# Class-token products in float32 column groups, and the panels and row loads moved around them

## The chip, the cores and the metric

The kernel runs as one program on the 8 cores of one Trainium2 chip, each core with 4 of the 32 images. The metric is the device time in microseconds (us) of the slowest core. Engines are named as in the profile: PE (matmul) with PEld (its weight load), DVE (vector), ACT (scalar), POOL (GpSimd) and SP, whose queue issues nearly all DMAs. A line such as L1318 is a line of the kernel before.

## The reference, cut to what matters

```python
h = _L0_tok_ref(log_dt, Lambda, x, 1024)             # 128 tokens of 1024 values per image
h = concatenate([broadcast(cls_tok), h], axis=1)     # one class token ahead of them
h = h + attention(layernorm(h), wq, wk, wv, wo)      # 32 heads of 32, 8 key/value heads
h = h + layernorm(h) @ sum(alphas * bases).T         # weights of +-1 times alpha, 4 terms
```

Attention is causal with a chunk mask. The class token is the same in all images, so its key row and its value row (256 values each) are computed once per core. They are subtracted from the other tokens' keys and values, and the class column enters the softmax apart.

## The kernel before, in words

The program has two parts. The **prelude** makes the tokens in 16 steps. In a step POOL makes B2 and G2 (L416, L417), DVE makes B1 and G (L676 to L680), PE multiplies them (L718), ACT evicts the product (L493), SP stores it to x_tok in DRAM (L336). Four steps are a quarter of every image's tokens. As rows of a 128x1024 tile, a quarter is loaded back (load_rows, L99), normalised and turned by PE, so that the token matrix stands transposed as a high part (th) and a low part (tl), two float32r halves.

- Tile 0 holds the class token, tiles 1 and 2 the first and second quarter. They are normalised on ACT: sums at L507, squares at L515, POOL's power for the reciprocal root at L404, the scaling at L524. PE turns them at L737, ACT makes the high part at L487, DVE the low part at L663. START, SQUARE, NORM, RSTD, TURN_AFTER, HIGH_AFTER, LOW_AFTER and SPLIT_AFTER give the steps after which each engine has these pieces in its program. ROWS_AFTER gives the step after whose store SP issues a quarter's load; load_rows first waits for the stores of all steps of that quarter and of the ones before.
- Tiles 3 and 4 (the third and fourth quarter; `("x", 2)` and `("x", 3)` in the schedule) go to xn and are normalised by DVE in the second part: statistics (L1177 to L1182), POOL's power (L1043), scaling (L1194), then PE's transposes (L1352), ACT's high part (L1115), DVE's low part (L1251).

The **transformer** follows one list, SEQ, made by schedule(). Every engine walks this list in the same order and takes from it what is its own, so an entry that waits holds up all that the same engine has behind it. Weights come in panels of 1 MB (0 values, 1 keys, 2 to 5 queries, 6 to 9 output, 10 to 13 feed-forward) into two buffers, stage[0] and stage[1]. ACT makes a panel's high part ("split"), DVE or POOL its low part ("low"), and SP loads the panel after next when the low part is done (L1009). A product of two such pairs is three passes (high·high, high·low, low·high; function three, L1318).

The entries around the change are: "ck" and "cv", the class token's key and value rows, each three(...) with the class column broadcast to 128 columns as the stationary side; "ckt" and "cvt", their transposes; "kp", the products of both key blocks for the first two quarters; "k", the same for the last two; "q" and "v", the query products per 128 outputs and the value products per image. The first part of the list reads:

```python
s = [("ns", 2), ("n", 2), ("ns", 3), ("ck",), ("kp", 0), ("n", 3)] + x(2) + [("kp", 1)] + x(3) + [("split", 2)]
s += [("cv",), ("ckt",), ("cvt",), ("low", 2), ("k", 0), ("split", 3), ("k", 1), ("q", 0), ("low", 3), ("q", 1)]
s += [("split", 4), ("q", 2), ("low", 4), ("q", 3), ("v", 0), ("v", 1)]
```

The first scores ("sc", L1412) come next. They need all four query products of the first head group, rotated by DVE (L1204, L1205) and POOL (L1091, L1094). Results go to PSUM banks in turn, and a product waits until DVE has taken what the bank held: v 1 has the bank of q 3.

Of the kernel before, what the change touches and what calls it, by code (L numbers as in the profile page):

```python
# [8 lines left out]
F32 = mybir.dt.float32  # L9
F32R = mybir.dt.float32r  # L10
BF16 = mybir.dt.bfloat16
ALU = mybir.AluOpType
# [3 lines left out]
P = 128  # L16
# [31 lines left out]
XK = 3  # L48
# [53 lines left out]
def prelude(nc, mem, io, block, scope):  # L102
# [8 lines left out]
    SQUARE, NORM, RSTD = 1, 2, 5  # L111
    TURN_AFTER = (8, 11, STEPS - 1)
    HIGH_AFTER = (8, 12, STEPS - 1)
    LOW_AFTER = 11
# [3 lines left out]
    SPLIT_AFTER = (9, 5)  # L118
    CHUNK_AFTER = {2: LATE, 5: LATE + 1}
    STORE_AFTER = {1: 2, 6: 3}  # L120
    ROWS_AFTER = {4: 0, 9: 1, 12: 2}
    A_QUARTERS = {1: 1, 4: 2, 7: 3}
    with ExitStack() as ctx:
# [59 lines left out]
        rows = [mem["xn"][0]] + [wfs[t % 2][:].rearrange("p i n -> p (i n)")[:, 0:D] for t in range(2)]  # L183
# [76 lines left out]
            multiplied, evicted, low_ready, turned, key_low)  # L260

        def tile_parts(t, half):

            i = slice(4 * half, 4 * half + 4)
            if t == 0:
                return mem["ch"][:, i, :], mem["cl"][:, i, :], pX[half][:, 0:4 * CW].rearrange("p (i c) -> p i c", i=4)
            return (quarter_columns(mem["th"], i, t - 1), quarter_columns(mem["tl"], i, t - 1),
                    pX[half].rearrange("p (i h b) -> p i b h", i=4, b=NB))
# [32 lines left out]
        def _(sp):  # L301
# [46 lines left out]
        def _(pool):  # L348
# [8 lines left out]
            G_.memset(mem["minus_half"][:], -0.5).then_inc(half_ready, 1)  # L357
            for c in range(NBASE):
                load_bases(c)
# [46 lines left out]
            for i in range(STEPS):  # L406
# [7 lines left out]
                if i % (STEPS // A_CUTS) == 0:  # L414
# [5 lines left out]
            pool.wait_ge(mem["split_high"], 2)  # L420
            pool.wait_ge(key_low, 1)
            G_.tensor_tensor(mem["w0"][:, 1].rearrange("p i n -> p (i n)"), mem["stage"][0][:],
                             mem["w0"][:, 0].rearrange("p i n -> p (i n)").bitcast(F32),
                             ALU.subtract).then_inc(mem["split_low"], 2)

        @block.scalar
        def _(act):
# [55 lines left out]
            def high_parts(t):  # L483
                for half in range(2):
                    act.wait_ge(turned, 2 * t + half + 1)
                    high, _, source = tile_parts(t, half)
                    nc.scalar.activation(high, source, ACT.Copy).then_inc(high_ready, 1)  # L487

            for i in range(STEPS):
# [29 lines left out]
                for t in after(i, NORM):  # L519
# [18 lines left out]
        def _(dve):  # L538
# [126 lines left out]
            for i in range(STEPS):  # L665
                if i == LOW_AFTER:
                    low_parts(0)
# [12 lines left out]
                V.tensor_tensor(G[u], pG[:], G2[u], ALU.add).then_inc(g_ready, 1)  # L680
            dve.wait_ge(mem["split_high"], 1)
# [3 lines left out]
            low_parts(1)  # L685
# [3 lines left out]
        def _(pe):  # L689
# [17 lines left out]
            for i in range(STEPS):  # L707
# [16 lines left out]
                if i in TURN_AFTER:  # L724
# [5 lines left out]
                    for half in range(2):  # L730

                        need(pe, low_ready, 2 * (t - 1) + half + 1)
# [22 lines left out]
ITEMS = ("x", "cv", "cvt", "ck", "ckt", "v", "k", "q", "o", "oc", "y", "f", "fc")  # L755


def schedule():
# [13 lines left out]
    s = [("ns", 2), ("n", 2), ("ns", 3), ("ck",), ("kp", 0), ("n", 3)] + x(2) + [("kp", 1)] + x(3) + [("split", 2)]  # L772
    s += [("cv",), ("ckt",), ("cvt",), ("low", 2), ("k", 0), ("split", 3), ("k", 1), ("q", 0), ("low", 3), ("q", 1)]
# [61 lines left out]
def banks_of(seq):  # L835
# [3 lines left out]
    for i, step in enumerate(seq):  # L839
        if step[0] in ITEMS:  # L840
            if step[0] == "k":

                bank[step], before[step] = 4 + step[1], None
                continue
            turn = (turn + 1) % (2 if i in attention else 4)
# [13 lines left out]
def panel_of(step):  # L859

    kind = step[0]
    first = {"cv": V_PANEL, "v": V_PANEL, "ck": K_PANEL, "k": K_PANEL, "q": Q_PANEL, "o": O_PANEL, "f": F_PANEL, "fc": F_PANEL}
# [5 lines left out]
def transformer(nc, mem, io, block):  # L868
# [16 lines left out]
    with ExitStack() as ctx:  # L885
# [31 lines left out]
        pt = [sb(f"pt{j}", [P, 4 * T]) for j in range(4)]  # L917
        ob = sb("ob", [P, 4 * T])
# [7 lines left out]
        vrow, krow = mem["last_tokens"][:, 0:KVW], mem["last_tokens"][:, KVW:2 * KVW]  # L926
# [6 lines left out]
        item_banks = pI + pS  # L933
# [32 lines left out]
        stored = sem("stored")  # L966

# [34 lines left out]
        def _(sp):  # L1002
            load_rows(sp, mem, io, range(STEPS - 1, STEPS), xn[1], mem["rows_loaded"][1])
            for n in range(2, PANELS):

                sp.wait_ge(split_low, n - 1)
                need(sp, sum_ready, min(n - 2, F_PANEL - 1) - O_PANEL + 1)
                src = io["panels"][n] if n < F_PANEL else io["wf"][n - F_PANEL].rearrange("p i n -> p (i n)")
                sp.dma_start(stage[n % 2][:], src).then_inc(panel_loaded[n % 2], 16)  # L1009
# [20 lines left out]
        def _(pool):  # L1030
            pool.wait_ge(const_loaded, 48)
            for k in range(XK):
                pool.wait_ge(mem["tok_stored"][k], 16 * len(range(k, STEPS, XK)))
            pool.wait_ge(mem["rows_turned"], 6)
            for t in pr:
# [481 lines left out]
```

## Time and profile before

| | |
|---|---|
| time, median of 3 runs | 314.86 us (314.0 to 316.11) |
| the profiled execution: time | 314.95 us |
| its spans by core | 307.9 to 313.1 us; core 5 is the slowest, core 6 next with 312.1, core 1 has 311.5 |
| busy share of the span on core 5 | PE 84%, DVE 67%, ACT 52%, POOL 49% |
| the chain that ended last, by engine | PE 65%, DVE 11%, POOL 7%, ACT 5%, DMA 5% |

The span runs from the first to the last instruction of one core; the profiled execution's own time is 1.85 us longer than the span of its slowest core. The trace is that of core 5 unless another is named. Starts are in us from the start of the span. The granted clock is the share of TensorE's full rate: 1.00 is 2.4 GHz, 0.50 is 1.2 GHz.

### The profile page before, as it was taken

What the parts mean: (1) busy time and instruction counts of PE and PEld (TensorE: products, weight loads), DVE (VectorE), ACT (ScalarE), POOL (GpSimd) and SP (SyncE); (2) the same over time, 40 slices, a digit from 0 to 9 for tenths busy, and PEclk for the clock granted to TensorE, in tenths of its full rate; (3) what the DMA queues carried; (4) which work ended last, traced back from release to release, by engine and by line L of the source; (5) the groups of instructions that cost most, each with busy time, mean ns of one, the idle gap of its engine ahead of it and who ended that gap; (6) DMA issues with size and microseconds to landing.
All of it is one profiled execution on the core that took longest, in us unless ns stands there. A gap on an engine that the chain in (4) does not pass through costs nothing.

```text
span 313.1 us, 7669 instructions; the slowest of 8 cores (307.9 to 313.1 us)
## 1 busy us (share of the span) xinstructions
PE 263.4 (84%) x3084; PEld 237.5 (76%) x3084; DVE 208.8 (67%) x373; ACT 164.0 (52%) x446; POOL 154.1 (49%) x127
## 2 busy tenths in 40 slices
PE   0086539676599999999999789999998999999996
PEld 0086438575499988998786477877987899999996
DVE  1999978799844843565949998996897785321111
ACT  2899815287606040046787697877988634300000
POOL 3568999999820365850586619200010088650000
PEclk9998556799779999999999999999999999999999
DMA  4958988765572363301233003400000003411111
GB/s 117 361 159 304 333 287 268 226 225 145 130 227 116 147 258 134 136 0 30 107 134 136 0 1 137 136 2 0 3 1 2 0 13 130 180 39 50 43 43 52
DMA packets 17203, 37.66 MB, mean 120 GB/s; under 512 B 9840, under 2 KB 12432, under 8 KB 13840
## 3 DMA queue, kind: packets, MB, share of 16 engines
q1 hardware_dynamic: 15872, 28.76, 28.4%
q0 software_dynamic: 1152, 8.39, 7.7%
q8 instruction: 25, 0.41, 0.5%
q14 instruction: 10, 0.08, 0.1%
q10 hardware_dynamic: 144, 0.02, 0.1%
HBM read 24.57 MB, written 8.40 MB: 105 GB/s over the span
## 4 chain that ended last, share of the span: by engine, by line
PE 65%; DVE 11%; POOL 7%; ACT 5%; issue 5%; DMA 5%; SPq 0%; DVEq 0%; ACTq 0%; POOLq 0%
PE pI L1318 35%; PE pS L1318 17%; PE pT L1423 4%; PE pO L1440 2%; PE pS L1412 2%; DMA small<-in_small 2%; ACT pr L1139 2%; POOL work L416 2%; POOL C L385 2%; DMA x_tok<-xk 1%; DMA wfs<-x_tok 1%; POOL work L417 1%; PE pW L718 1%; PE pI L1352 1%; DVE tl L1248 1%
## 5 line engine op out<-in xcount | busy, mean ns | idle before, releaser
L1139 ACT ACTIVATE pr<-pr,top 128x128 f32<-128x128 f32 x128 | 49.7, 395 | 24.1 <-DVE top L1264 24.1
L1318 PE MATMUL pI<-w,th 128*128 128x256 f32 x208 | 39.2, 288 | 1.3 <-DVE x L1303 1.2
L698 PE MATMUL pW<-pick,base 128*128 128x32 bf16 x768 | 21.3, 184 | 21.5 <-POOL pick L367 16.8
L698 PEld LDWEIGHTS pW<-pick,base 128*128 128x128 bf16 x768 | 20.6, 102 | 22.1 <-POOL pick L367 16.9
L718 PE MATMUL pW<-work 128*64 128x64 f32 x512 | 21.2, 244 | 16.3 <-DVE work L680 8.5
L1303 DVE TENSOR_TENSOR x<-pI,x 128x256 f32<-128x256 f32 x37 | 15.4, 420 | 28.8 <-PE pI L1318 28.8
L1318 PEld LDWEIGHTS pI<-w,th 128*128 128x128 f32 x208 | 32.3, 191 | 2.7 <-DVE x L1303 1.5
L718 PEld LDWEIGHTS pW<-work 128*64 128x64 f32 x512 | 19.2, 156 | 18.0 <-issue 15.7
L1091 POOL TENSOR_TENSOR rs<-rs,rope 128x512 f32<-128x512 f32 x9 | 15.5, 1724 | 32.4 <-DVE rs L1205 19.2
L1318 PE MATMUL pI<-w,tl 128*128 128x256 f32 x104 | 29.4, 282 | 0.0
L1318 PE MATMUL pI<-wh,th 128*128 128x256 f32 x96 | 28.3, 295 | 0.0
L1151 ACT ACTIVATE pt<-pT 128x512 f32<-128x512 f32 x32 | 18.9, 590 | 15.9 <-PE pT L1423 12.7
L1318 PE MATMUL pI<-wh,tl 128*128 128x256 f32 x96 | 27.1, 283 | 0.0
L1318 PE MATMUL pI<-wl,th 128*128 128x256 f32 x96 | 27.1, 283 | 0.0
L1139 ACT ACTIVATION_READ_ACCUMULATOR pr<-pr,top 128x1 f32 x128 | 24.7, 193 | 0.0
L1080 POOL COPY last_tokens<-rec 128x512 f32<-128x512 f32 x8 | 6.8, 855 | 35.4 <-DVE rec L1272 35.4
L1264 DVE TENSOR_REDUCE top<-pr 128x4 f32<-128x516 f32 x32 | 22.1, 691 | 1.1
L1260 DVE TENSOR_TENSOR pr<-pS,mask 128x512 f32<-128x512 f32 x32 | 21.6, 674 | 1.6 <-PE pS L1412 1.6
L1423 PE MATMUL pT<-ident,pr 128*128 128x128 f32 x128 | 19.8, 277 | 3.2 <-ACT pt L1151 3.0
L1318 PEld LDWEIGHTS pI<-wh,th 128*128 128x128 f32 x96 | 18.3, 191 | 3.4 <-issue 3.4
L1318 PE MATMUL pI<-th,w 128*128 128x512 f32 x64 | 20.8, 396 | 0.0
L1318 PEld LDWEIGHTS pI<-w,tl 128*128 128x128 f32 x104 | 19.8, 191 | 0.0
(245 smaller groups left out, 778.1 us busy)
## 6 DMA issues: line engine op xcount, KB each, us to landing
stage<-in_panels SPq DMA_DIRECT2D x10, 1024.0 KB, 5.4
base<-in_bases POOLq DMA_DIRECT2D x8, 1024.0 KB, 9.3
wf<-wfs SPq DMA_DIRECT2D x4, 1024.0 KB, 7.0
stage<-wf SPq DMA_DIRECT2D x4, 1024.0 KB, 5.0
x<-x_tok SPq DMA_DIRECT2D x4, 512.0 KB, 8.8
out_tokens<-x SPq DMA_DIRECT2D x16, 128.0 KB, 1.9
x_tok<-xk SPq DMA_DIRECT2D x10, 128.0 KB, 3.8
wfs<-x_tok SPq DMA_DIRECT2D x2, 512.0 KB, 3.9
```

The source lines that it names most:

```text
L385: G_.tensor_tensor(t[:], t[:], mpart("C"), ALU.mult).then_inc(scaled, 1)
L698: last = nc.tensor.matmul(pW[n % 2 if n < LATE else 1][:, i, OB * b:OB * (b + 1)], base[n % NBASE][:, b, P * i:P * (i + 1)], pick[:, NPART ...
L718: last = nc.tensor.matmul(pK[i % 2][64 * r:64 * r + NB * NA, q * NBT:(q + 1) * NBT], G[u][:, h * NB * NA:(h + 1) * NB * NA], b[u][:, h * N ...
L1080: nc.gpsimd.tensor_copy(recb.rearrange("p (m j d) -> p m j d", m=4, j=4), rec[u % 2][:].rearrange("p (j m) -> p m j", m=4).unsqueeze(3) .b ...
L1091: nc.gpsimd.tensor_tensor(both(rs[r % 2][:]), both(rs[r % 2][:]), sin, ALU.mult).then_inc(sin_done, 1)
L1139: last = nc.scalar.activation(v, v, ACT.Exp, scale=-1.0, bias=top[par][:, 4 * j + m:4 * j + m + 1], accum_out=sums[par][:, 4 * j + m:4 * j ...
L1151: nc.scalar.activation(pt[j][:], pT[:], ACT.Copy).then_inc(pt_copied, 1)
L1260: V_.tensor_tensor(v, four(pS[j]), mask[:].unsqueeze(1).broadcast_to([P, 4, T]), ALU.add).then_inc(masked, 1)
L1264: V_.tensor_reduce(tops(top[par], j), with_zero(pr[par], j), AX.X, ALU.min).then_inc(top_ready, 1)
L1303: V_.tensor_tensor(res, bank[:, 0:PW], res, ALU.add).then_inc(item_taken, 1)
L1318: last = nc.tensor.matmul(out, lhs(a, i), rhs(b, i), start=(i == blocks.start and k == 0), stop=(i == blocks.stop - 1 and k == 2))
L1423: last = nc.tensor.transpose(pT[:, m * T:(m + 1) * T], pr[u % 2][:, c:c + T], ident[:])
```

## The change

- The class token's rows are computed from the raw float32 panels in stage[0] and stage[1] with a float32 class column (c32). Eight products each go to four groups of 32 output partitions, two per group, with 32 equal columns as the stationary side. ACT copies the result to SBUF (vrow, krow, now in pt[2]). "cvt" and "ckt" become products with a column of 1/32, which add the four groups; "cvt" also makes the value row on all partitions. The class tile's high and low parts in the prelude go.
- Panels 2 and 3 are loaded into the probability buffers pr[0] and pr[1] instead of stage; SP waits there for the stores of the fused weights only. Panels 4 and 5 go to stage[0] and stage[1] and wait for the value and key panels' low parts and for the class products.
- The value panel's low part moves from POOL's end of the prelude to DVE, as ("low", 0) behind ("q", 1). The zero columns of pr are set at ("low", 3).
- In the prelude the loads of the second and third quarter's rows stand one step sooner, the rows have buffers of their own, the scaling of tiles 1 and 2 comes one step later, and the value panel's split moves from step 9 to step 11. DVE makes the low part of tile 1 ahead of the key panel's, and that of tile 2 ahead of tile 3's statistics.

```diff
-    SQUARE, NORM, RSTD = 1, 2, 5
+    SQUARE, NORM, RSTD = 1, (2, 3, 3), 5
-    SPLIT_AFTER = (9, 5)
+    SPLIT_AFTER = (11, 5)
-    ROWS_AFTER = {4: 0, 9: 1, 12: 2}
+    ROWS_AFTER = {4: 0, 8: 1, 11: 2}
...
-                    sp.wait_ge(wf_stored[q % 2], 32)
                     load_rows(sp, mem, io, steps, rows[q + 1], rows_loaded[q])
...
             norm_parts(STEPS)
-            pool.wait_ge(mem["split_high"], 2)
-            pool.wait_ge(key_low, 1)
-            G_.tensor_tensor(mem["w0"][:, 1].rearrange("p i n -> p (i n)"), mem["stage"][0][:],
-                             mem["w0"][:, 0].rearrange("p i n -> p (i n)").bitcast(F32),
-                             ALU.subtract).then_inc(mem["split_low"], 2)
...
+            low_parts(1)
             dve.wait_ge(mem["split_high"], 1)
             V.tensor_tensor(mem["w1"][:, 1].rearrange("p i n -> p (i n)"), mem["stage"][1][:],
                             mem["w1"][:, 0].rearrange("p i n -> p (i n)").bitcast(F32),
                             ALU.subtract).then_inc(key_low, 1)
-            low_parts(1)
...
-    s = [("ns", 2), ("n", 2), ("ns", 3), ("ck",), ("kp", 0), ("n", 3)] + x(2) + [("kp", 1)] + x(3) + [("split", 2)]
-    s += [("cv",), ("ckt",), ("cvt",), ("low", 2), ("k", 0), ("split", 3), ("k", 1), ("q", 0), ("low", 3), ("q", 1)]
+    s = [("cv",), ("ck",), ("kp", 0), ("ns", 2), ("n", 2)] + x(2) + [("kp", 1), ("cvt",), ("ckt",), ("ns", 3), ("n", 3), ("split", 2)] + x(3)
+    s += [("low", 2), ("k", 0), ("split", 3), ("k", 1), ("q", 0), ("low", 3), ("q", 1), ("low", 0)]
     s += [("split", 4), ("q", 2), ("low", 4), ("q", 3), ("v", 0), ("v", 1)]
...
+        stage_of = lambda n: pr[n - K_PANEL - 1][:, 0:IC * PW] if n in (K_PANEL + 1, K_PANEL + 2) else stage[n % 2][:]
...
-                sp.wait_ge(split_low, n - 1)
+                if n == K_PANEL + 1:
+                    for k in range(2):
+                        sp.wait_ge(mem["wf_stored"][k], 32)
+                elif n == K_PANEL + 3:
+                    sp.wait_ge(value_low, 1)
+                    sp.wait_ge(class_ready, 1)
+                elif n == K_PANEL + 4:
+                    sp.wait_ge(mem["key_panel_low"], 1)
+                    sp.wait_ge(class_ready, 2)
+                elif n > K_PANEL + 4:
+                    sp.wait_ge(split_low, n - 3)
...
+                elif kind in ("cv", "ck"):
+                    raw = V_PANEL if kind == "cv" else K_PANEL
+                    bank = item_banks[6 + raw]
+                    pe.wait_ge(mem["class_column_ready"], 2)
+                    pe.wait_ge(panel_loaded[raw], 16)
+                    for i in range(IC):
+                        rows = slice(CW * (i % 4), CW * (i % 4) + CW)
+                        last = nc.tensor.matmul(bank[rows, 0:KVW], mem["c32"][:, i:i + 1].broadcast_to([P, CW]),
+                                                stage[raw][:, PW * i:PW * (i + 1)], start=(i < 4), stop=(i >= 4))
+                    last.then_inc(class_ready, 1)
...
                 elif kind in ("cvt", "ckt"):
-                    pe.wait_ge(item_taken, ITEM[kind[:2],] + 1)
+                    pe.wait_ge(class_copied, 1 if kind == "cvt" else 2)
                     row = vrow if kind == "cvt" else krow
                     for kb in range(2):
-                        last = nc.tensor.transpose(bank[:, P * kb:P * (kb + 1)], row[:, P * kb:P * (kb + 1)], ident[:])
+                        last = nc.tensor.matmul(bank[:, 2 * kb:2 * kb + 2], row[:, P * kb:P * (kb + 1)],
+                                                mem["share"][:].broadcast_to([P, 2]), start=True, stop=True)
+                    if kind == "cvt":
+                        last = nc.tensor.matmul(bank[:, KVW:2 * KVW], mem["share"][:].broadcast_to([P, P]), row[:],
+                                                start=True, stop=True)
...
                 elif kind == "k":
+                    pe.wait_ge(item_taken, ITEM["x", 3, 1] + 1)
                     last = key_part(step[1], KEY_PARTS[1])
```

## Rows read from the trace of the kernel before

**Rows 1.** Windows; columns: stretch, length, busy us of PE, PEld, DVE, ACT, POOL, clock, DMA.
```profile
79.70:85.50 5.80, 2.70 (x40) 2.60 (x41) 4.93 (x7) 3.09 (x8) 5.36 (x2) 0.78 0.36 117
85.50:101.50 16.00, 15.61 (x117) 15.40 (x117) 7.98 (x15) 5.78 (x8) 2.52 (x5) 0.87 0.55 176
101.50:135.10 33.60, 33.60 (x198) 29.71 (x198) 16.55 (x26) 4.01 (x3) 20.93 (x14) 1.00 0.42 157
135.10:313.10 178.00, 168.91 (x1473) 149.65 (x1472) 114.20 (x205) 98.14 (x331) 60.57 (x50) 1.00 0.16 54
```

**Rows 2.** The chain in order of time, 66 to 102: start, us, what.
```profile
66.96 4.45 DMA x_tok<-xk
71.53 4.32 DMA wfs<-x_tok
...
85.92 4.60 PE pI L1318 x24
90.51 2.88 PE pS L1318 x24
...
97.13 0.87 PE pI L1352 x8
98.01 2.82 PE pS L1318 x24
...
100.85 0.42 DVE last_tokens L1281
...
101.42 0.41 PE pI L1364 x2
```

**Rows 3.** The page's DMA issues: count, size, median us to landing.
```profile
wfs<-x_tok SPq DMA_DIRECT2D x2, 512.0 KB, 3.9
```

**Rows 4.** Timeline of ACT at the prelude's end: start, us, line, what [idle before].
```profile
72.22 1.90 ACT L533 ACTIVATE w<-stage 128x2048 fp32r<-128x2048 f32 x1
...
79.77 0.30 ACT L518 ACTIVATE p_var<-p_squares,small 128x1 f32<-128x1 f32 x1
```

**Rows 5.** Timeline of DVE at the prelude's end.
```profile
79.60 2.28 DVE L682 TENSOR_TENSOR w<-stage,w 128x2048 fp32r<-128x2048 f32 x1
81.79 1.28 DVE L663 TENSOR_TENSOR tl<-pW,th 128x512 fp32r<-128x512 f32 x2
```

**Rows 6.** Timeline of POOL at the prelude's end, core 5.
```profile
80.14 2.15 POOL L404 TENSOR_TENSOR p_rstd<-p_var,minus_half 128x1 f32<-128x1 f32 x1 [1.26 <-ACT p_var L518]
```

**Rows 7.** Timeline of POOL and DVE at the same place, core 1.
```profile
80.11 0.55 POOL L404 TENSOR_TENSOR p_rstd<-p_var,minus_half 128x1 f32<-128x1 f32 x1 [0.67 <-ACT p_var L518]
...
80.15 2.29 DVE L682 TENSOR_TENSOR w<-stage,w 128x2048 fp32r<-128x2048 f32 x1
```

**Rows 8.** The chain in order of time, 160 to 168.
```profile
164.81 0.99 PE pO L1440 x8
165.81 0.84 PE pI L1386 x4
```

**Rows 9.** Timeline of DVE, 91 to 100.
```profile
91.46 1.29 DVE L1177 BATCH_NORM_STATS2 stats<-xn 128x6 f32<-128x512 f32 x2 [3.03 <-DMA xn<-x_tok]
...
93.84 0.81 DVE L1194 TENSOR_SCALAR xn<-xn,mv,rstd 128x1024 f32<-128x1024 f32 x1 [0.32 <-POOL rstd L1043]
...
98.24 1.29 DVE L1251 TENSOR_TENSOR tl<-pI,th 128x512 fp32r<-128x512 f32 x2 [2.38 <-ACT th L1115]
```

**Rows 10.** Timeline of SP: the issue of panel 4.
```profile
104.48 0.33 SPq L1009 DMA_DIRECT2D stage<-in_panels  x1
```

**Rows 11.** Timeline of ACT: panel 4's split.
```profile
110.36 1.92 ACT L1111 ACTIVATE w<-stage 128x2048 fp32r<-128x2048 f32 x1 [8.05 <-DMA stage<-in_panels]
```

**Rows 12.** Timeline of DVE: panel 4's low part, then the last query's rotation.
```profile
125.21 2.28 DVE L1237 TENSOR_TENSOR w<-stage,w 128x2048 fp32r<-128x2048 f32 x1
129.41 0.69 DVE L1204 TENSOR_TENSOR QT<-pI,rope 128x512 f32<-128x512 f32 x1 [1.92 <-PE pI L1318]
```

**Rows 13.** The chain in order of time, 97 to 150: two query products.
```profile
113.05 10.88 PE pS L1318 x48
```

More of the change, by code:

```diff
@@ L181, in prelude @@
         wfs = [sb(f"wfs{i}", [P, IC, PW]) for i in range(2)]
-        rows = [mem["xn"][0]] + [wfs[t % 2][:].rearrange("p i n -> p (i n)")[:, 0:D] for t in range(2)]
+        rows = [mem["xn"][0]] + [sb(f"rows{t}", [P, D]) for t in range(2)]
         unused = D1a
@@ L518, in _ @@
                     nc.scalar.activation(var[r], squares[r], ACT.Identity, bias=signs[r, 10:11]).then_inc(var_ready, 1)
-                for t in after(i, NORM):
+                for t in (t for t, first in enumerate(START) if first + NORM[t] == i):
                     r = tile_rows(t)
@@ L754 @@
 STATS = {"ns": "n", "ms": "m"}
-ITEMS = ("x", "cv", "cvt", "ck", "ckt", "v", "k", "q", "o", "oc", "y", "f", "fc")
+ITEMS = ("x", "cvt", "ckt", "v", "k", "q", "o", "oc", "y", "f", "fc")
 def schedule():
@@ L844, in banks_of @@
                 continue
+            if step[0] in ("cvt", "ckt"):
+                bank[step], before[step] = (6 if step[0] == "cvt" else 7), None
+                continue
             turn = (turn + 1) % (2 if i in attention else 4)
@@ L932, in transformer @@
         pR = pO
-        item_banks = pI + pS
+        item_banks = pI + pS + [pT, pO]
         const_loaded = mem["const_loaded"]
@@ L1044, in _ @@
                                             ALU.pow).then_inc(rstd_ready, 1)
+                if step == ("low", K_PANEL + 2):
+                    pool.wait_ge(split_low, 2)
+                    for k in range(XK):
+                        pool.wait_ge(mem["tok_stored"][k], 16 * len(range(k, STEPS, XK)))
+                    pool.wait_ge(mem["rows_turned"], 6)
+                    for t in pr:
+                        nc.gpsimd.memset(t[:].rearrange("p (n k) -> p n k", k=TZ)[:, :, T:TZ], 0.0).then_inc(zeros_ready, 1)
                 if kind == "low" and step[1] not in VECTOR_SPLITS:
@@ L1110, in _ @@
                         act.wait_ge(scored, 4 * UNITS)
-                    nc.scalar.activation(wh[place_of(n)].rearrange("p i n -> p (i n)"), stage[n % 2][:],
+                    nc.scalar.activation(wh[place_of(n)].rearrange("p i n -> p (i n)"), stage_of(n),
                                          ACT.Copy).then_inc(split_high, 1)
+                elif kind in ("cv", "ck"):
+                    bank = item_banks[6 if kind == "cv" else 7]
+                    act.wait_ge(class_ready, 1 if kind == "cv" else 2)
+                    nc.scalar.activation((vrow if kind == "cv" else krow)[:], bank[:, 0:KVW], ACT.Copy).then_inc(class_copied, 1)
                 elif kind in ("x", "y"):
@@ L1223, in _ @@
                 if kind in STATS:
-                    statistics(step)
                     if step == ("ns", 2):
                         mem["low_of_last_rows"]()
+                    statistics(step)
                 elif kind in ("n", "m"):
@@ L1278, in _ @@
                     dve.wait_ge(item_ready, number + 1)
-                    if kind in ("cv", "ck"):
-                        dve.wait_ge(mem["tok_stored"][(STEPS - 1) % XK], 16 * len(range((STEPS - 1) % XK, STEPS, XK)))
-                        V_.tensor_copy((vrow if kind == "cv" else krow)[:], bank[:, 0:KVW]).then_inc(item_taken, 1)
-                    elif kind in ("cvt", "ckt"):
-                        src = bank[:, 0:2 * P].rearrange("p (k t) -> p k t", k=2)[:, :, 0]
+                    if kind in ("cvt", "ckt"):
+                        src = bank[:, 0:4].rearrange("p (k t) -> p k t", k=2)[:, :, 0]
                         if kind == "ckt":
@@ L1450, in build @@
                "panel_loaded": [ctx.enter_context(nc.semaphore(f"panel_loaded{i}")) for i in range(2)]}
-        for name, shape in (("xc", [P, D]), ("ident", [P, P]), ("mask", [P, T]), ("rope", [P, 2 * T]), ("minus_half", [P, 1])):
+        for name, shape in (("xc", [P, D]), ("ident", [P, P]), ("mask", [P, T]), ("rope", [P, 2 * T]), ("minus_half", [P, 1]),
+                            ("share", [P, 1]), ("c32", [P, IC])):
             mem[name] = ctx.enter_context(nc.sbuf_tensor(name, shape, F32))
```

67 lines of the change are left out of this document (37 added, 30 removed).

## The prediction

> **What bounds the kernel now.** I read the windows by stage first. From 101.5 us on PE is busy for 33.60 of 33.60 us, before that for 15.61 of 16.00, and in the 178 us behind for 168.9 [rows 1]: from the first class product (85.9) to the end the kernel is PE's, and whatever leaves PE waiting there is added to the end. Ahead of it stands a stretch in which PE works 2.70 of 5.80 us [rows 1]. The chain in order of time says what it waits for there: the store of step 7's tokens (66.96, 4.45 us), the load of the second quarter's rows (71.53, 4.32 us) [rows 2], tile 2's statistics on ACT and POOL's power [rows 4, 6]. So the change pays where it takes PE work out behind 85.9 or brings tile 2 sooner, and costs where it makes PE wait. I follow three points: when tile 2 is ready for PE's transposes, when PE reaches the last key products ("k" 0), when the first scores start.
>
> **Part 1, tile 2.** The load of the second quarter's rows stands a step sooner in SP's program, but it waits for step 7's store, which lands at 66.96 + 4.45 = 71.41, and is issued at 71.53 already [rows 2]. So the issue doesn't move; step 9's store now goes behind it. Other loads of this size bound the landing: two of this kind have a median of 3.9 us [rows 3], one took 4.32 [rows 2], so the other took some 3.5. Landing moves by between 0 and -0.8 us; I take -0.4, the median.
> Behind the landing ACT has tile 2's sums, and then, new at this place, the value panel's split of 1.90 us [rows 4]. Before, that split ran at 72.22, while ACT would have waited for the rows anyway; that cover is gone, as ACT now sits in the wait for the rows ahead of the split. Behind it are queued the evictions of steps 12 and 13, tile 1's high part, tile 2's squares and its variance. So the variance moves from 79.77 by 1.9 - 0.4 = +1.5.
> POOL's power was 2.15 us long from 80.14 to 82.29 [rows 6], beside DVE's subtraction of the key panel, 79.60 to 81.88 [rows 5]; on core 1, where it began 0.04 us ahead of DVE's, it took 0.55 [rows 7]. I read: it waited for DVE, and ended 0.4 us behind it. Now DVE makes tile 1's low part first (1.28 us, [rows 5]), so the key panel's subtraction runs from about 81.0 to 83.2, the variance comes at 81.3 to 81.6, and the power ends at 83.65: +1.4. If it slips in ahead of DVE, tile 2 isn't later at all; if the rows aren't sooner either, +1.9. I take **+1.4**.
> The Trainium skill (SBUF — State Buffer, section "SBUF: two separate sides") says that DVE and GpSimd share a port pair as an exclusive lock: a DVE operation with two SBUF inputs and a GpSimd one that reads SBUF exclude each other for a whole instruction. Rows 6 and 7 agree (2.15 against 0.55 us). By this rule the move is worse on the cores that escaped before; that is a rival below.
>
> **Part 2, from the class products to "k" 0.** Before: 24 passes of ck 4.60, kp 0 2.88, transposes 0.87, kp 1 2.87 (as kp 0), transposes 0.87, cv 2.82, copy 0.42, transposes and the gap 0.56: 85.92 to 101.83, 15.9 us [rows 2].
> After: cv and ck are 8 products of 256 columns each, in four column groups, two float32 passes per product as with the attention's product of the same shape (8 passes of 512 columns in four groups, 0.99 us in all [rows 8]). The same number of columns, so 0.99 each at full clock, twice that at half. The clock mean is 0.78 and 0.87 in this region [rows 1], and 24 passes took 4.60 there against 2.88 later [rows 2]. Between 2.0 and 4.0 for both I take 3.3, as PE's wait ahead of the transposes is there as before and most of them falls in the half-clock stretch. kp 0, transposes, kp 1: 6.6. cvt: two narrow products and one of 256 columns, between 0.4 (the transposes it replaces, [rows 2]) and 1.2; I take 0.9. ckt 0.4.
> Now the schedule's order decides. On DVE the statistics of the fourth quarter (tile 4) stand behind cvt and ckt, and cvt's result exists only when PE has done kp 1. Before, these statistics ran at 91.46, as soon as the rows had landed, under PE's key products [rows 9]; **that cover is gone**. From the end of cvt: the value row's copy 0.42 [rows 2], three small ones 0.5, then statistics, POOL's power, scaling, 91.46 to 94.65 = 3.2 [rows 9]: 4.1 us, of which ckt hides 0.4. PE waits 3.7 us ahead of tile 4's transposes. Then "k" 0 waits for DVE's low part of them: from the first transpose (97.0, [rows 2]) to the low part's end (98.24 + 1.29 = 99.53, [rows 9]) some 2.6 us, of which 0.87 is PE's work. Before, cv's 2.82 us lay over that; now cv is gone from here, and PE waits 1.8.
> Sum: 3.3 + 6.6 + 0.9 + 4.1 + 2.7 = 17.6 against 15.9: **+1.7**. PE's work falls by about 3.8 us, its waits grow by 5.5. Bounds: +0.4 if the class products run at full clock, +2.7 at half clock with a dear cvt.
>
> **Part 3, panel 4.** SP loads panel 4 into stage[0] when the value panel's low part is done. That was done at the prelude's end; now it stands on DVE behind q 1's rotation. Before: load issued at 104.48 [rows 10], landed and split from 110.36 (5.9 us, 1.92 [rows 11]); its low part on DVE, 2.28, stood ready between q 2 and q 3 [rows 12]. Now, from the end of q 1's rotation R: low part of values 2.3, load 5.9, split 1.9, low part of panel 4 2.3, and behind it on DVE the rotation of q 3 (two operations like the 0.69 one, [rows 12]; 1.3): q 3's bank is free at R + 13.7. PE needs from R: the rest of q 2 and q 3 (10.88 [rows 13] less the 1.3 that the rotation took) and v 0 (2.88, as kp 0): R + 12.5. v 1, which takes q 3's bank, is **+1.2** late; the scores behind it too, as POOL's two rope operations end at about the same time. Bounds: 0 (load of 4.7 or so instead of 5.9, with the token loads that share its queues) to +1.5.
>
> **Part 4, the clock.** Where PE did little (2.70 of 5.80 us) the mean clock fell [rows 1], and 24 passes then took 1.7 us more than later ones [rows 2]. A wait of 3.7 and one of 1.8 us close together, in a region that ran at 1.00 before, can bring the same once more: 0 to +2.0. I take **+1.1**, since part of the half rate would lie over the second wait.
>
> **Costed at nothing:** the third quarter's rows (issued some 2 us sooner, yet its statistics on DVE now stand behind tile 2's low part, long after the landing); panels 2 and 3 in pr (SP issues them behind the last rows, as before, whatever buffer they go to); POOL's freed subtraction (POOL then waits for DVE anyway); the tiny class tile parts; tile 1's scaling a step later (PE's step 12 starts about where ACT's late evictions let it start before); the value panel's subtraction beside POOL's rope of q 1 (that rope is needed only with q 3's). If one of these covers fails it costs a microsecond or less.
>
> **The sum.** Against the profiled execution's 314.95 us (which is 0.09 above the median of the runs shown): +1.4 + 1.7 + 1.2 + 1.1 = +5.4: **320.3 us**. The profiled core is the slowest by 1 us; the other cores have parts 2 to 4 alike.
>
> **Rivals.**
> - *Cores that escaped are now blocked.* On core 1 the power began before DVE's subtraction [rows 7]. Shifted by 1.5 it falls behind one that starts only 1.28 later, and would end about 84.1 instead of 80.66: +3.45 instead of +1.4. Its span was 311.5, so it ends 0.4 us behind core 5's new end: with the upper clock price of 2.0, 321.6. For: rows 6 against 7. Against: on each core it hangs on tenths.
> - *The column groups don't overlap.* Then 32 passes of 0.21 us (four took 0.84, [rows 8]) are 6.7 instead of 2.0 at full clock: +4.7, 325.0. Against: 0.99 us for the attention's 8 passes.
> - *Half of it is hidden.* The power slips in ahead of DVE (part 1 at 0), the class products run at full clock (part 2 at +0.4), the clock doesn't fall again: with part 3, 316.6.
> - *Not slower: the freed PE work counts.* One thing would have to differ: tile 4 is scaled when PE gets to its transposes. Then the 3.7 us of wait is gone: part 2 is -2.0, the clock has no reason to fall, and the time is 314.95 + 1.4 - 2.0 + 1.2 = 315.5; with part 1 and 3 at their low ends 312.9. It decides at the point where cvt reaches DVE later than tile 4's rows have landed (91.4). I find cvt at about 98, and no other order on DVE.
>
> **How the numbers follow.** Measurement tells about 1% (3.1 us) from no change. Forecast 320.3: 0.52. Blocked cores: 0.14. No overlap of groups: 0.06. Half hidden: 0.17. Freed work counts: 0.11, a third of it below 311.8. So faster by over 1%: 0.04; within 1% (below 318.1): half hidden and the rest of the freed work: 0.24; slower: 0.72. The range goes from 315.3 (it takes in the half-hidden case and the freed work at its own price, 315.5) to 324.0 (the blocked cores with the upper bounds of parts 2 and 3 beside that of part 4); outside are serial groups and the freed work with everything else at its low end. The forecast's own range, by the bounds of its parts, is 317.5 to 322.5.
>
> **What would show it.** Part 1: rows load issued within 0.3 us of step 7's landing, ACT's value split right behind tile 2's sums, POOL's power long and ending behind DVE's key subtraction, PE's last prelude transposes 1 to 2 us later. Part 2: a PE gap of 3 to 4 us ended by DVE's scaling of xn ahead of eight transposes, and a second of 1 to 2 us ended by DVE's low part; class products of about 1 us each at full clock. Part 3: DVE waiting for ACT's split of panel 4, v 1 waiting for DVE's rotation. Part 4: a granted clock of 0.50 behind these gaps. I am wrong if the gap ahead of tile 4's transposes is short, or if PE's stretch up to the scores shrinks.

## The result, and the profile after

| | before | after |
|---|---|---|
| time, median of 4 runs | 314.61 us (314.0 to 316.11) | 326.94 us (325.94 to 328.22) |
| ratio | | **1.0398** [1.0338, 1.0458] |
| profiled execution: time; slowest core and its span | 314.95 us; core 5, 313.1 us | 326.33 us; core 2, 324.5 us |
| spans of the eight cores | 307.9 to 313.1 us | 312.3 to 324.5 us |
| PE on that core | 84% | 82% |

The change makes the kernel 4.0% slower. The ratio is taken over the runs in the fast state, three of the four after, and so differs a little from that of the medians (1.0392). The direction was forecast, the size was not: 320.3 us, with a range up to 324.0. The profiled execution is 11.4 us longer where +5.4 was forecast.

The page of after, core 2: span, PE's busy time, and its granted clock in 40 slices of 8.1 us.

```profile
span 324.5 us, 7651 instructions; the slowest of 8 cores (312.3 to 324.5 us)
...
PE 266.8 (82%) x3074; PEld 237.9 (73%) x3074; DVE 210.2 (65%) x371; ACT 164.4 (51%) x448; POOL 149.7 (46%) x127
...
PEclk9998557799597699979999999999999999999999
```

The windows of after on core 2, cut where [rows 1] were cut: tile 2's wait, the stretch up to "k" 0, from there to the first scores, and the rest.

```profile
79.70:87.60 7.90, 4.81 (x73) 4.19 (x69) 4.05 (x5) 4.98 (x11) 2.19 (x1) 0.56 0.41 101
87.60:106.20 18.60, 13.51 (x107) 10.93 (x106) 9.51 (x21) 6.38 (x9) 1.10 (x2) 0.78 0.48 140
106.20:146.60 40.40, 37.49 (x196) 33.43 (x196) 18.16 (x25) 4.18 (x3) 19.50 (x14) 0.89 0.38 115
146.60:324.50 177.90, 168.93 (x1473) 149.63 (x1472) 114.17 (x205) 97.93 (x331) 62.20 (x51) 1.00 0.17 58
```

The last window is as long as before (177.9 against 178.0 us) and holds the same work. All of the loss lies ahead of 146.6, and the clock column says what goes with it: 0.56, 0.78 and 0.89 where [rows 1] have 0.78, 0.87 and 1.00. The chain in order of time on the same core goes through that stretch.

```profile
71.07 4.70 DMA rows<-x_tok
...
77.18 1.89 ACT w L530
...
81.85 2.20 POOL p_rstd L402
...
85.70 1.97 PE pW L735 x8
87.67 1.87 PE pT L1436 x16
89.53 1.56 PE pO L1436 x16
91.10 3.07 PE pS L1345 x24
...
95.04 2.88 PE pS L1345 x24
...
99.62 1.20 DVE stats L1202 x2
...
102.78 1.11 PE pS L1379 x4
...
106.25 8.22 PE pS L1345 x48
...
126.65 2.28 DVE w L1259
128.95 7.46 DMA stage<-in_panels
...
140.59 0.62 DVE QT L1229
...
141.97 4.64 PE pI L1345 x24
146.61 1.10 PE pS L1450 x32
```

PE's three waits in it, from its timeline (start, us, line, what, and in brackets the idle time ahead of it and what ended it):

```profile
102.78 1.11 PE L1379 MATMUL pS<-ident,xn 128*128 128x128 f32 x4 [3.64 <-DVE xn L1219]
...
106.25 0.55 PE L1345 MATMUL pS<-th,w 128*128 128x256 f32 x1 [1.50 <-DVE tl L1280]
...
141.97 0.78 PE L1345 MATMUL pI<-w,th 128*128 128x256 f32 x2 [2.86 <-DVE rs L1230]
```

Between the three points of the forecast, core 2 after against core 5 before:

| stretch | before | after | forecast | measured |
|---|---|---|---|---|
| span's start to tile 2's transposes | 83.95 | 85.70 | +1.4 | +1.75 |
| from there to "k" 0 | 17.64 | 20.55 | +1.7 | +2.9 |
| "k" 0 to the first scores | 33.46 | 40.29 | +2.3 | **+6.8** |
| first scores to the end | 178.0 | 178.0 | 0 | 0 |

The first row compares different cores, and the point that it measures spreads over the cores: before, tile 2's transposes start between 81.4 and 85.7 us, on core 2 at 82.67. The later rows are firmer. From tile 2's transposes to "k" 0 it was 15.0 to 17.6 us before and 18.7 to 21.0 after, from "k" 0 to the first scores 33.46 to 33.47 on all eight cores before and 35.1 to 40.3 after, and the last stretch is 177.9 to 178.4 us on every core of both kernels.

The last +6.8 has three parts: k 0 and k 1 took 8.05 us against 5.83 before, by their starts, for the most part at half clock (+2.2); PE waited 2.86 us ahead of v 1; and v 1, behind that wait and for the most part at half clock, took 4.64 us where 24 passes take 2.87 at full clock (+1.8).

The cores are not alike. The two waits of the second row are the same on all eight (3.64 and 1.50 us). On cores 1, 5 and 7 (spans 312.3 to 315.4) nearly all that is there of the third row is the first part, at +1.3 to +1.4. Cores 0, 2, 4 and 6 have the wait ahead of v 1 (1.6 to 2.9 us), and on 0, 2 and 4 the clock falls behind it; on these four and on core 3 POOL's power is long. The experiments take these differences apart.

### The profile page after: what moved, and what is told of

The parts are those of the page before. It is cut to its first block, busy times and chain, and to the rows that moved or that the text cites. A ratio compares the mean times of both kernels' runs of the same rounds, so it can differ in the third digit from the quotient of the medians.

```text
span 324.5 us, 7651 instructions; the slowest of 8 cores (312.3 to 324.5 us)
## 1 busy us (share of the span) xinstructions
PE 266.8 (82%) x3074; PEld 237.9 (73%) x3074; DVE 210.2 (65%) x371; ACT 164.4 (51%) x448; POOL 149.7 (46%) x127
## 4 chain that ended last, share of the span: by engine, by line
PE 59%; DVE 13%; POOL 7%; DMA 7%; ACT 6%; issue 5%; SPq 0%; DVEq 0%; ACTq 0%; POOLq 0%
PE pI L1345 30%; PE pS L1345 15%; PE pT L1461 3%; DMA stage<-in_panels 2%; PE pO L1478 2%; PE pS L1450 2%; DMA small<-in_small 2%; ACT pr L1162 2%; POOL work L414 2%; POOL C L383 1%; DMA rows<-x_tok 1%; DMA x_tok<-xk 1%; PE pI L1379 1%; POOL work L415 1%; PE pW L713 1%
## 5 line engine op out<-in xcount | busy, mean ns | idle before, releaser
L1345 PE MATMUL pI<-w,th 128*128 128x256 f32 x208 | 40.8, 296 | 4.2 <-DVE rs L1230 2.9
L1345 PEld LDWEIGHTS pI<-w,th 128*128 128x128 f32 x208 | 33.5, 198 | 5.7 <-DVE rs L1230 3.1
L713 PE MATMUL pW<-work 128*64 128x64 f32 x512 | 22.3, 250 | 17.1 <-DVE work L675 8.2
L713 PEld LDWEIGHTS pW<-work 128*64 128x64 f32 x512 | 20.3, 162 | 18.8 <-issue 15.7
L1130 ACT ACTIVATE w<-stage 128x2048 fp32r<-128x2048 f32 x5 | 9.6, 1913 | 31.2 <-DMA stage<-in_panels 29.3
L1055 POOL TENSOR_TENSOR rstd<-mv,minus_half 128x1 f32<-128x1 f32 (+1 forms) x7 | 3.8, 549 | 42.0 <-DVE mv L1207 42.0
## 6 DMA issues: line engine op xcount, KB each, us to landing
x<-x_tok SPq DMA_DIRECT2D x4, 512.0 KB, 11.4
```

The costliest lines, as they stand in the source:

```text
L713: last = nc.tensor.matmul(pK[i % 2][64 * r:64 * r + NB * NA, q * NBT:(q + 1) * NBT], G[u][:, h * NB * NA:(h + 1) * NB * NA], b[u][:, h * N ...
L1130: nc.scalar.activation(wh[place_of(n)].rearrange("p i n -> p (i n)"), stage_of(n), ACT.Copy).then_inc(split_high, 1)
L1345: last = nc.tensor.matmul(out, lhs(a, i), rhs(b, i), start=(i == blocks.start and k == 0), stop=(i == blocks.stop - 1 and k == 2))
```

## The experiments

Ratios are against the kernel before, timed in the same session on the same chip. After stands at 1.0398; a hundredth is 3.15 us. Each edit is made to the kernel after.

| edit | ratio to before | points off after |
|---|---|---|
| 1 statistics of tile 4 ahead of kp 1 | 1.0156 [1.0128, 1.0184] | -2.4 |
| 2 value panel's low part ahead of the keys and queries | 1.0258 [1.0222, 1.0294] | -1.4 |
| 3 POOL's power ahead of the key panel's low part | 1.0289 [1.0259, 1.0320] | -1.1 |
| 4 value split behind step 9 again | 1.0231 [1.0180, 1.0283] | -1.7 |
| 5 dummy products in the two waits | 1.0271 [1.0231, 1.0311] | -1.3 |
| 6 token rows loaded behind panel 6 | 1.0343 [1.0299, 1.0388] | -0.5, within the intervals |
| 7 edits 1, 2 and 4 together | 0.9988 [0.9957, 1.0019] | -4.1 |
| 8 edits 2 and 4, class products behind tile 4 | 0.9987 [0.9956, 1.0018] | -4.1 |
| 9 edits 2 and 4, class products apart | **0.9914** [0.9882, 0.9946] | -4.8 |
| 10 panel 5 held back, token rows as in 6 | 1.0314 [1.0278, 1.0350] | -0.8, the intervals overlap a little |

**1. The order of the statistics.**

```
-    s = ... + x(2) + [("kp", 1), ("cvt",), ("ckt",), ("ns", 3), ("n", 3), ("split", 2)] + x(3)
+    s = ... + x(2) + [("ns", 3), ("n", 3), ("kp", 1), ("cvt",), ("ckt",), ("split", 2)] + x(3)
```

> Tile 4's statistics and scaling stand ahead of kp 1 and the class column products in the list, nothing else differs from the changed kernel. Theory (the wait ahead of tile 4's transposes costs its 3.64 us, and the half clock behind it 2.2 us more in the two k products, 8.2 us instead of 5.8): the gap is under 0.5 us, k 0 and k 1 take about 5.8 us, 5 to 6 us off the 326.9, about 321. Rival (the wait only moves: PE then waits as long for tile 4's low part, or the clock falls all the same because of the wait ahead): under 2 us off, 325 or more.

320.96 us. The wait ahead of tile 4's transposes is down from 3.64 to 0.6 us on all cores, and k 0 and k 1 take 5.83 us on seven of the eight. So 3.1 us less of this wait are worth 2.4 points, 7.6 us by the ratios and 6.0 by the medians: more than their length, as the half clock behind the wait goes too. What remains is seen on the slowest core, 5, in its chain:

```profile
102.21 8.65 PE pS L1345 x48
...
125.36 6.81 DMA stage<-in_panels
...
137.73 4.51 PE pI L1345 x24
```

The one core that kept a slow pair of key products is also the one whose v 1, behind a long load of panel 4 and a wait of 2.2 us, ran at half clock; cores 1, 3 and 7 wait there 1.4 to 2.7 us too, run v 1 at full clock and end at 315.1 to 316.1.

**2. The value panel's low part sooner.**

```
-s += [("low", 2), ("k", 0), ("split", 3), ("k", 1), ("q", 0), ("low", 3), ("q", 1), ("low", 0)]
+s += [("low", 2), ("split", 3), ("low", 3), ("low", 0), ("k", 0), ("k", 1), ("q", 0), ("q", 1)]
```

> The value panel's low part stands on DVE ahead of k 0 (with panel 3's split and low part, which its load order needs, ahead of it too), so panel 4 is issued some 15 us sooner; the rest is the changed kernel. Theory (v 1 waits for the last query's rotation, which stands behind panel 4's low part): the wait of 1.6 to 2.9 us ahead of v 1 on the slow cores and the half clock behind it (v 1 4.6 us instead of 2.9) go, 3 to 5 us off, 322 to 324. Rival (the gap at v 1 is the load's contention with the tokens' loads, which moves with it, or DVE's rotations of the keys are now late instead): under 1.5 us off.

323.19 us. Panel 4's load starts at 114.9 us on the slowest core instead of 129, and no core waits ahead of v 1. All eight cores now end within 318.0 to 322.3: what had set core 2 apart was that wait and its clock. What all had in this run is a power of 1.9 us or more and long half-clock stretches, so the rest of the loss is not in panel 4.

**3. POOL's power first.**

```
+            dve.wait_ge(rstd_ready, 3)
             dve.wait_ge(mem["split_high"], 1)
             V.tensor_tensor(mem["w1"][:, 1].rearrange("p i n -> p (i n)"), mem["stage"][1][:],
```

> DVE waits for tile 2's power before it subtracts the key panel; one wait is added to the changed kernel, nothing else. Theory (the cores at 320 to 324 us are those on which POOL's power was blocked, 1.9 to 2.4 us instead of 0.55; the later transposes then bring the long stretches at half clock): the power takes 0.55 us on all cores, the stretch at half clock ahead of the class products shrinks from 10.2 to 3.4 us, all cores end at 313 to 317, time 316 to 319. Rival (what divides the cores is something else, the memory they share or the clock by itself): the power is short, but the slowest cores stay above 321 and the time moves by under 2 us.

324.65 us. The power takes 0.55 us on all cores, and the first half-clock stretch on core 2 shrinks from 10.2 to 6.8 us, but that is worth 1.1 points only. The slowest cores, 0 and 2 (321.8 and 322.3), now have a short power, and still load panel 4 in 6.8 to 6.9 us and wait 2.2 to 2.3 ahead of v 1. The theory that the power's length decides which cores are last falls. Panel 4's load divides them: the five cores on which it took 6.0 us or more end at 317.8 to 322.3, the three with 4.8 to 4.9 at 313.3 to 316.1.

**4. The value split behind step 9.**

```
-    SPLIT_AFTER = (11, 5)
+    SPLIT_AFTER = (9, 5)
```

> The value panel's split goes back to step 9, the rest is the changed kernel. Theory (the split behind tile 2's sums delays its variance by 1.9 us, which puts POOL's power behind DVE's subtraction): variance about 1.9 us sooner, power 0.55 us on nearly all cores, time 315 to 319, about as when DVE waits for the power, or 0 to 2 us below it. Rival (ACT had slack there, the split's place costs nothing): 325 to 328.

322.47 us, less of a gain than expected. The split is again where ACT waits for the rows, and the power is 0.55 us on all cores, as the variance now precedes DVE's subtraction. Cores 0, 2, 4 and 6 end at 312.3 to 314.7, a little behind the cores of before; cores 1, 3, 5 and 7 load panel 4 in 6.6 to 7.2 us, wait 2.0 to 2.6 ahead of v 1 and end at 317.2 to 319.2. The forecast of 315 to 319 had not kept that wait in the sum, and missed by it.

**5. Dummy products.** 24 products ahead of tile 4's transposes and nine ahead of k 0 write a bank part that nobody reads; nothing else is changed.

```
+                if step in (("x", 3, 0), ("k", 0)):
+                    pe.wait_ge(item_taken, ITEM["x", 2, 0] + 1)
...
+                    three(spare, lambda k, i: W[k][:, i, 0:P], lambda k, i: held[k][:, i],
+                          range(IC) if kind == "x" else range(3))
```

> The changed kernel, with 24 extra products of 256 columns on PE in the wait ahead of tile 4's transposes and 9 in the wait ahead of k 0, into a bank that nothing reads; they fill the two waits and shorten neither. Theory (the half clock follows from PE's idling in these waits): no 0.50 stretch around 100 us, k 0 and k 1 take 5.8 us instead of 7 to 8.2, 1 to 3 us off the 326.9, 324 to 326. Rival (the half clock comes from the earlier wait, or the k products are slow for another reason): the k products stay above 7 us and the time is 327 or, by the extra work, more.

324.57 us. PE does more, the data come no sooner, and the kernel is 1.3 points faster. The chain on the slowest core, 1:

```profile
104.19 0.67 PE pS L1379 x4
...
106.95 5.98 PE pS L1345 x48
...
127.42 6.97 DMA stage<-in_panels
...
139.96 4.63 PE pI L1345 x24
```

Beside the chain of after: the four transposes 0.67 us against 1.11, k 0 and k 1 5.98 against 8.22. On all eight cores these products now take 5.8 us, with no half-clock stretch near them. v 1, behind a wait that was left empty, keeps its 4.63 us. So the waits' second price, the clock, is shown by itself.

**6. The token rows behind panel 6.** In after SP issues four loads of token rows (512 KB each) right behind panel 4's.

```
-                if n == K_PANEL + 3:
+                if n == K_PANEL + 5:
                     for b in range(NB):
```

> The changed kernel with the four loads of the tokens (2 MB) issued behind panel 6 instead of panel 4. In all runs so far panel 4 took 4.8 us on one core of each pair (0 and 1, 2 and 3, ...) and 6 to 7.5 on the other, and only the latter had PE waiting ahead of v 1. Theory (the later core of a pair has its panel behind the other's burst of panel 4, tokens and panel 5): with 2 MB less in the burst the slower load is 5 to 6 us, the wait ahead of v 1 under 1 us on all cores, 2 to 3.5 us off, about 324. Rival (the load is slow by the panel's own size and its neighbour's panel, the tokens stand behind it anyway): the slower load stays above 6 us and the time moves by under 1 us.

327.19 us. The slower load of each pair of cores still takes 5.8 to 7.0 us and the waits ahead of v 1 stay at 0.75 to 2.4 on six cores. So it isn't the token rows alone.

**10. Panel 4 alone.** As 6, and panel 5 waits:

```
+                if n == K_PANEL + 4:
+                    sp.wait_ge(split_low, 3)
                 need(sp, sum_ready, min(n - 2, F_PANEL - 1) - O_PANEL + 1)
```

> Of the kernel after, with the loads behind panel 4 held back: panel 5 waits until panel 4's low part is done, and the attention's token rows come behind panel 6. Then nothing else is loaded by the same core while panel 4 is, and the neighbour's panel 5 starts some 9 us after its panel 4. Theory (panel 4 takes 6 to 7.5 us on one core of each pair because its neighbour, some 3 us ahead, is already loading panel 5 and the token rows): both cores of a pair at 4.7 to 5.5 us, PE's wait ahead of v 1 under 1 us on all cores, 323 to 325 us. Rival (it is the two panel 4 loads themselves that overlap, or the place of the core): the slower of the pair stays at 6 to 7.5 us, the wait at 1.5 to 2.9 us, 326 to 328 us.

325.3 us. Panel 4 lands in 4.7 to 5.5 us on every core, and the waits of over 1 us ahead of v 1 are gone (0.8 to 0.9 on cores 0 and 7, 0.4 or less on the others). The chain on core 2, whose load took 7.46 us in after:

```profile
131.86 4.92 DMA stage<-in_panels
...
142.35 3.13 PE pI L1347 x24
```

v 1 takes 3.13 us instead of 4.64, with 0.33 us of wait ahead of it. So it is the loads behind panel 4 that stretch it, and panel 5 is enough (in 6 it followed at once, without the token rows). It isn't needed either: before, panel 5 came 12 us later and only the token rows stood behind panel 4, and yet the load took 5.0 to 7.4 us. The pair's faster core has its own panel 5 just behind as well, and still took 4.8 to 5.7 us in 6; so I read it as the neighbour's. That was only argued: each core's starts count from its own zero, so that the overlap of two cores can't be read from the rows, and no run held back the panel 5 of one core alone. The Trainium skill (HBM Reference, section "Specifications (TRN2)") says that the two cores of a pair share one memory domain's bandwidth; that in after just one core of each pair was late agrees with it. In experiment 3 both cores of one pair, 6 and 7, were (6.0 and 6.3 us). The time is only 0.8 points lower, just outside the 323 to 325 expected: on core 2 the second quarter's rows took 6.09 us to land in this run, 4.70 in after.

**7 and 8. Back to the time of before.**

```
7: -s = ... x(2) + [("kp", 1), ("cvt",), ("ckt",), ("ns", 3), ("n", 3), ("split", 2)] + x(3)
   +s = ... x(2) + [("ns", 3), ("n", 3), ("kp", 1), ("cvt",), ("ckt",), ("split", 2)] + x(3)
8: -s = [("cv",), ("ck",), ("kp", 0), ("ns", 2), ("n", 2)] + x(2) + ...
   +s = [("kp", 0), ("ns", 2), ("n", 2)] + x(2) + [("ns", 3), ("n", 3), ("kp", 1)] + x(3) + [("cv",), ("ck",), ("cvt",), ("ckt",), ("split", 2)]
both: edits 2 and 4
```

> The changed kernel with tile 4's statistics ahead, the value panel's low part sooner and the value panel's split at step 9, all three together. Theory (the loss is these three waits and the half clock behind them; they are apart, so they add up but for the clock they share): about 313 to 316, no wait of over 2 us on PE from the class products to the scores. Rival (something else of the change costs too, such as the class products in column groups): 318 or more.

> As the one with three undone, and the class products and their column sums stand behind tile 4's transposes instead of ahead of kp 0, so that they lie over the wait for tile 4's low part. Theory (PE's work is about 3.8 us less than before and no wait is left that isn't covered): 311 to 313.5, faster than before. Rival (DVE or ACT is now late with the class rows, or the transposes of tiles 3 and 4 wait for their scaling as kp 0 alone doesn't cover it): 314 to 317.

316.36 us and 316.29 us against 316.05: no difference from before. Singly the three edits of 7 take off 7.6, 4.4 and 5.3 us, together 12.9 and not 17.3; I read that as the time being that of the slowest core, with each edit helping other cores. With 7 the loss is undone to within the interval, a little above the forecast of 313 to 316. What it still has is a wait of 1.7 to 3.8 us ahead of k 0 on all cores, and k 0 and k 1 take 7.3 to 8.5 us on six of them, against 5.83 before; there, as I read it, the PE work that the class products save is paid back. In 8, forecast at 311 to 313.5, the class products lie over that wait, and two others open on all cores (1.6 to 2.2 and 1.8 us). Core 0, the core that ended last:

```profile
86.14 0.55 PE L1345 MATMUL pS<-th,w 128*128 128x256 f32 x1 [2.09 <-DVE tl L660]
96.05 0.66 PE L1379 MATMUL pS<-ident,xn 128*128 128x128 f32 x4 [1.80 <-DVE xn L1219]
```

So moving the products as a block only moves the wait, as the rival of 8 had it.

**9. The class products apart.** One product for each wait, and panel 2's split behind tile 4's high parts:

```
+s = [("cv",), ("kp", 0), ("ns", 2), ("n", 2)] + x(2) + [("ns", 3), ("n", 3), ("kp", 1), ("ck",)] + x(3) + [("cvt",), ("ckt",), ("split", 2)]
+(edits 2 and 4)
```

> Of the kernel after, with the shorter lags put back (the value split behind step 9 again, the value panel's low part ahead of k 0) and the class products taken apart: cv ahead of kp 0, ck behind kp 1, cvt and ckt behind tile 4's transposes, the statistics of tile 4 ahead of kp 1. Theory (each PE wait in this region is 1.5 to 2.2 us long and goes where an independent class product is laid over it; with it goes the half clock behind it): cv (1.07 us) shortens the wait ahead of kp 0 from 1.8 to 2.2 us to about 1, ck the one ahead of tile 4's transposes from 1.8 to about 0.7, and cvt and ckt hold 1.2 of the 1.7 us ahead of k 0; against the 316.3 us with both products behind tile 4 that is -1.7 to -2.3, so 314 to 314.6 and at most 0.5% below the kernel before. Rival (the waits are set by DVE and POOL, whose start is moved by the same work, so that what PE saves ahead of kp 0 comes back ahead of k 0): 316 to 317, and a wait of over 1.5 us ahead of k 0.

313.2 us against 315.31, 0.9% below before with the whole interval below 1, and better than the 314 to 314.6 expected: the best kernel of this study. PE's timeline on its slowest core, 6, in the profiled execution (310.92 us, the fastest of the seven):

```profile
84.30 1.07 PE L1436 MATMUL pT<-stage,c 128*32 128x256 f32 x16
85.99 0.35 PE L1345 MATMUL pS<-th,w 128*128 128x256 f32 x1 [0.62 <-issue]
...
93.00 1.07 PE L1436 MATMUL pO<-stage,c 128*32 128x256 f32 x16
94.88 0.65 PE L1379 MATMUL pS<-ident,xn 128*128 128x128 f32 x4 [0.81 <-DVE xn L1219]
97.64 0.36 PE L1345 MATMUL pS<-th,w 128*128 128x256 f32 x1 [0.45 <-DVE tl L1280]
```

No wait in this region is above 1.1 us on any core, none shows a half-clock stretch between 76 and 300 us, and the eight spans lie within 307.2 and 309.1. By the medians, taken in different sessions, this is 13.7 us below the kernel after, with the same products: only the places of these, of the panel pieces and of one group of statistics differ. The gain against the kernel before I read as the cheaper class products', whose form now costs no cover; no run has the old products in these places.

## Why the prediction was wrong

**Part 1 held** in mechanism. Its size, +1.75 for +1.4, is in part luck: it is that of core 2 after against core 5 before, and core 2 by itself moved by 3.0 us (82.67 to 85.70), core 5 by -1.0. The rows were issued 0.05 us behind step 7's landing, ACT's split stood behind tile 2's sums, and POOL's power ran beside DVE's subtraction and ended 0.4 us behind it. The timeline of core 2, then of core 1:

```profile
81.35 2.28 DVE L678 TENSOR_TENSOR w<-stage,w 128x2048 fp32r<-128x2048 f32 x1
...
81.85 2.19 POOL L402 TENSOR_TENSOR p_rstd<-p_var,minus_half 128x1 f32<-128x1 f32 x1 [2.40 <-ACT p_var L515]
```

```profile
81.34 0.55 POOL L402 TENSOR_TENSOR p_rstd<-p_var,minus_half 128x1 f32<-128x1 f32 x1 [1.80 <-ACT p_var L515]
81.45 2.28 DVE L678 TENSOR_TENSOR w<-stage,w 128x2048 fp32r<-128x2048 f32 x1
```

A start of 0.11 us ahead of DVE's, instead of 0.50 behind it, is worth 1.6 us. The Trainium skill (SBUF — State Buffer, section "SBUF: two separate sides") says that whichever of the two starts first has the ports that they share for its whole instruction, and both timelines agree. The load took 4.70 us and not the median's 3.9, so that next to nothing of the -0.4 was there. The missing 0.35 isn't the load's, though: the power ended 0.4 us behind DVE's subtraction, and that ran from 81.35 to 83.63 and not from about 81.0 to 83.2. What the load decided is that the power came behind it at all. By an estimate from these rows, a load of 3.9 us would have brought the power to 81.05, ahead of DVE's start.

**Part 2 held** in its waits (3.7 and 1.8 forecast, 3.64 and 1.50 measured) and its products (3.3 forecast, 1.87 + 1.56 = 3.43). Of the 1.2 us missing, 0.2 is the base (15.9 by the chain, 15.7 by the timeline), 0.1 the class products, 0.2 the key products, -0.1 the column sums and the wait behind them, and 0.8 the stretch from tile 4's first transpose to k 0: 3.5 us instead of 2.7, because the transposes behind the first wait ran at half clock (the first four 1.11 us against 0.67 in experiment 5).

**Part 3 is the first step that failed,** in the size of one term. I took 5.9 us for panel 4's load from [rows 10, 11], and bounds of 4.7 and 6.2 (0 and +1.5). It took 7.46 on core 2, 6.2 to 6.8 on three others and 4.7 to 4.8 on four. The chain behind it is as forecast: low part of values, load, split, DVE's low part of panel 4, q 3's rotation, then v 1. With 5.9 this gave +1.2; with 7.46 it is 2.86 (+1.56 for the load, within 0.1). I had read one core's load for a time that is the slowest core's, and held that the other cores have this part alike. The trace of before shows otherwise: there the same load took 5.0 to 7.4 us over the eight cores, so that an upper bound of 6.2 was too low from the start. Core 2 of before, with the issue and the split that waited for it:

```profile
102.91 0.33 SPq L1009 DMA_DIRECT2D stage<-in_panels  x1
...
110.28 1.92 ACT L1111 ACTIVATE w<-stage 128x2048 fp32r<-128x2048 f32 x1 [9.55 <-DMA stage<-in_panels]
```

Experiment 2 takes the wait away by starting the load sooner, experiment 10 by making it short.

**Part 4 is the second, and the larger one.** I gave the clock +1.1 for both waits of part 2 and none behind v 1's wait. It took 0.8 in the stretch of tile 4's transposes, 2.2 in k 0 and k 1 and 1.8 in v 1: some 4.8 in all, of which 4.0 behind "k" 0. Two things were wrong in that step. The upper bound of +2.0 came from one half-clock stretch in [rows 1, 2], and I used it once, though the change put in a third wait far from the other two. And I saw PE's waits and its clock as separate terms, with the one partly over the other; experiment 5 shows that the second comes on top, in full-rate work that lies behind. Why the slow stretch behind tile 4's wait is longer on some cores was not settled: in after it reaches some 3 us into k 0 on the three cores with a short power and some 4 to 5 us on the others, but in experiment 4 both occur with a short power.

Together the misses are 0.35 in part 1, 0.4 in part 2 without its clock, 1.7 in part 3 and 3.7 in part 4, which make up, to within 0.2, the 6.0 us between +5.4 and +11.4.

**Two sums of the forecast** don't follow from its terms. The bounds of its parts add up to 315.4 and 323.1, not to 317.5 and 322.5. The blocked cores with the upper bounds of parts 2 to 4 come to 322.9, not to 324.0.

**The parts at nothing** stayed there. The last 178 us hold no trace of the change.

**The rivals.** *Cores that escaped are now blocked* came true on cores 3, 4 and 6 (power 1.9 to 2.4 us, 0.55 before), not on core 1, which it had named (0.55 again); but experiment 3 shows that this doesn't set the slowest core, and at 321.6 it missed the same clock and load terms. *The groups don't overlap* fell: a class product takes 1.07 us at full clock (experiment 9), within 0.1 of the 0.99 that I took from [rows 8]. *Half is hidden* and *the freed PE work counts* fell with the waits; yet the mechanism of the last is what experiments 1 and 9 set free: there tile 4 is scaled when PE gets to it, and with the other two edits the kernel ends at 313.2, in the range that this rival had (312.9 to 315.5).

## What to carry to other kernels

Work taken off the bounding engine is worth nothing where it was the cover of a wait: before an independent product is made cheap or moved, list what each wait behind it is, and hand one piece of it to each wait rather than the block to one. A wait of PE can have two prices, its length and the half-rate products behind it (on core 2 of after 4.8 us of clock on 8.0 us of waits); sum both for the slowest core, once per wait, though not every wait pays the second. A load that is issued just in time should be costed by its slowest core (7.5 us here, where another took 4.7; the trace of before had 7.4 and 5.0) and started with that much to spare.

## What the runs showed of the hardware

- In each pair of cores (0 and 1, 2 and 3, and so on) of after, one core's 1 MB load of panel 4 took 4.7 to 4.8 us and the other's 6.2 to 7.5. With panel 5 held back and the token rows moved, all eight took 4.7 to 5.5. Before, with the token rows right behind and panel 5 later, it took 5.0 to 5.7 on one core of each pair and 5.9 to 7.4 on the other.
- The half clock came behind waits of 2.0 to 3.6 us in a region that had run at the full one, in experiment 7 behind some of 1.7: 24 passes took 2.87 us at the full clock and 4.64 with most of them at half, a class product 1.07 and 1.94. Behind the wait ahead of v 1 it came on some cores only (in experiment 1, with waits of 1.4 to 2.7 us, on one of four).
- The length of POOL's power of one column, 0.55 or 1.9 to 2.7 us, hung on a tenth of a microsecond in its start: 0.03 us ahead of DVE's subtraction it took 0.56 (experiment 6, core 2), 0.03 us behind it 2.67 (experiment 1, core 7).
